# Output projection of a vision transformer kernel: one PSUM bank per token tile instead of per image

## The chip, the cores and the metric

The kernel runs on one core of one Trainium2 chip. The metric is the device time in microseconds (us) of one execution. The runs shown are three, and one further execution was taken with the hardware profiler.

## The reference, cut to what matters

```python
# 64 images, 196 tokens of 192 channels, 12 heads of 16
h = patches(x) @ Wp.T + bp
q, k, v = (split_heads(h @ W.T + b) for W, b in ((Wq, bq), (Wk, bk), (Wv, bv)))
score = sigmoid(einsum('bhif,bhjf->bhij', q, k) / sqrt(192) + bias)
attn = einsum('bhij,bhjf->bihf', score, v)
h = layernorm(h + attn.reshape(b, n, 192) @ Wo.T + bo)
xn = rms_norm(h) * norm_weight
logits = einsum('sd,btd->bst', normalised_slots, l2_normalize(xn))
dispatch, combine = softmax(logits, over tokens), softmax(logits, over slots)
y = einsum('btd,bst->bsd', xn, dispatch)
y = gelu(y @ fc1[s] + fc1_bias) @ fc2[s] + fc2_bias     # per slot, 64 slots
out = layernorm(h + einsum('bsd,bst->btd', y, combine))
```

The change touches one place: the sum `h + attn @ Wo.T`, before `bo` is added and before the first layernorm.

## The kernel before, in words

The images go through the first stage in 32 pairs. All engines run the stage as a pipeline written out by hand: each engine has its own list of steps, and semaphores tie them together. Channels lie on partitions in this stage. Channels 0 to 127 of both images of a pair are in `hM`, 128 partitions by 392 columns (196 tokens of image 0, then of image 1). The other 64 channels are in `hL`: image 0 on partitions 0 to 63, image 1 on 64 to 127, 196 columns. The attention result has the same layout in PSUM: `ps_g[3]` holds the main 128 channels, `ps_g[2]` the 64 others. ScalarE copies them into `aTM` (`main_out`, line 869, signals `aM_ready`) and `aTL` (`rest_out`, line 873, signals `aL_ready`).

The output projection (`o_proj`, lines 569 to 596) turns this round: tokens on partitions, 98 at a time (a token tile; an image has two), 192 channels along the row. In PSUM it adds up three things: `h` itself, brought over by products with the identity matrix; the main channels of the attention times `wo_s`; and the other channels times `wo_l`. It uses two banks, `ps_g[0]` and `ps_g[2]`, one for each image, with both token tiles side by side. The 64 last channels of `h` come by four ordinary matmuls with a 64 by 64 identity (line 581), the 128 others by four transposes (line 585). Then follow four matmuls of line 590 and four of line 594. A matmul of fp32 data shows in the trace as two instructions, a transpose as one. `ps_g[2]` is also the bank that `attend_rest` fills, so `o_proj` may write it only once ScalarE's copy is out of it, which is `aL_ready`.

Within a pair, TensorE's `step` (lines 604 to 634) runs six groups of scores (line 534), and between them the other work: the attention of the pair before (lines 550 and 565), scores, `o_proj` of the pair before, scores, `tok_rest` (line 471) of the pair ahead, scores, `values` (lines 515 and 520), scores, `qk` (lines 478 and 482), scores, attention, and `tok_main` (line 461). ScalarE turns each group of scores into sigmoids (line 845, two instructions), which TensorE must wait for before it writes the next group, as they share four banks. Between the first and the second group of a pair ScalarE runs `main_out` and `rest_out`; behind the second it runs `h_main` (line 852), which overwrites `hM` and therefore waits for `tr_done`, the signal that `o_proj` has done its transposes. VectorE's `residual` (line 1152) waits for `o_done`, adds `bo` to the two banks and writes `rt`, four rows of 192 for each partition, in the order image, then token tile; SyncE stores `rt` to DRAM. The sums then go through `row_moments` and what follows it, while `values` of a later pair waits for `r_ready` before it writes the two banks again. The projection of the last pair is run inside the next stage (line 738), behind the first transposes of that stage (line 667).

Later stages: the slots (lines 656 to 733), the experts, for which 74 MB of weights are loaded (lines 374 and 380), and the combination with the last layernorm.

Of the kernel before, what the change touches and what calls it, by code (L numbers as in the profile page):

```python
# [20 lines left out]
ALU = mybir.AluOpType  # L21
ACT = mybir.ActivationFunctionType
AX_X = mybir.AxisListType.X

NB, NTOK, D = 64, 196, 192
# [3 lines left out]
TT = 2  # L29
TP = NTOK // TT  # L30
# [10 lines left out]
MAIN = 128  # L41
# [104 lines left out]
def vit_tower(nc, x, wp, bp, attn_bias, wqk, wqk_lo, bqk, masks, wv, wv_lo, bv, wo, wo_lo, bo, slots, scale, w1, b1, w2, b2,  # L146
# [5 lines left out]
    with ExitStack() as ctx:  # L152
# [6 lines left out]
        def bank(i, n=1):  # L159
            return psum[:, i * BANK:(i + n) * BANK]  # L160
# [3 lines left out]
        ident = keep.take(128, 128)  # L164
# [31 lines left out]
        wv_s, wv_l, wo_s, wo_l = (p1.take(128, D) for _ in range(4))  # L196
        hM = [p1.take(128, TWO) for _ in range(2)]
        hL = [p1.take(128, NTOK) for _ in range(2)]
# [5 lines left out]
        aTM, aTL = p1.take(128, TWO), p1.take(128, NTOK)  # L204
        bv_b, bo_b = (p1.take(TP, TT, D) for _ in range(2))
        nw_b = p1.take(TP, D)
        zeros, idle_c = p1.take(128, 128), p1.take(128, 1)
        rt = [p1.take(TP, 4, D) for _ in range(2)]
# [46 lines left out]
        ps_g = [bank(4 + g) for g in range(4)]  # L255
# [5 lines left out]
        def tiles(b, p, n):  # L261
            return b[0:p, 0:2 * n].rearrange("p (t n) -> p t n", t=2)
# [177 lines left out]
        def _(pe):  # L440
            mm, tr = nc.tensor.matmul, nc.tensor.transpose
# [58 lines left out]
            def rows_of(g):  # L500
                return tiles(ps_g[g], TP, D)

            def cols(i, t):
                return slice(i * NTOK + t * TP, i * NTOK + t * TP + TP)
# [63 lines left out]

            def o_proj(p):

                pe.wait_ge(aM_ready, p.n + 1)
                pe.wait_ge(aL_ready, p.n + 1)
                if isinstance(p.n, int) and p.n == IMG2 - 1:
                    pe.wait_ge(r_ready, NB - 3)
                else:
                    pe.wait_ge(q01_ready, p.n + 2)
                banks = [rows_of(g) for g in (0, 2)]
                for t in range(TT):
                    for i in range(2):
                        rows = slice(64 * i, 64 * i + 64)  # L580
                        mm(banks[i][:, t, MAIN:D], hL[p.par][rows, t * TP:(t + 1) * TP], ident[rows, rows],
                           start=t == 0, stop=False)
                for i in range(2):
                    for t in range(TT):
                        last = mm(banks[i][:, t, 0:MAIN], hM[p.par][:, cols(i, t)], ident, start=False, stop=False,
                                  is_transpose=True)
                last.then_inc(tr_done, 1)
                for i in range(2):
                    for t in range(TT):
                        mm(banks[i][:, t, :], aTM[:, cols(i, t)], wo_s, start=False, stop=False)  # L590
                for t in range(TT):
                    for i in range(2):
                        rows = slice(64 * i, 64 * i + 64)
                        last = mm(banks[i][:, t, :], aTL[rows, t * TP:(t + 1) * TP], wo_l[rows, :], start=False,  # L594
                                  stop=t == TT - 1)
                last.then_inc(o_done, 1)

            def slots_transposed():
# [5 lines left out]
            def step(p, first=False, next_too=True, second_too=True):  # L604
# [7 lines left out]
                if not first:  # L612
                    o_proj(prv(p))
# [122 lines left out]
            attend_rest(at(IMG2 - 1))  # L736
            pe_step(Step(0, 0))
            o_proj(at(IMG2 - 1))
            route(pe, pe_step, 1)

# [89 lines left out]
        def _(act):  # L830
            fn = nc.scalar.activation
# [38 lines left out]

            def rest_out(p):
                act.wait_ge(attL_done, p.n + 1)
                fn(aTL, ps_g[2][:, 0:NTOK], ACT.Copy).then_inc(aL_ready, 1)

            def step(p, first=False, next_too=True):
                ahead = nxt(p)
                sigmoid(p, 0, 0, first)
                if not first:
                    main_out(prv(p))
                    rest_out(prv(p))  # L880
                sigmoid(p, 0, 1, first)
                if next_too:
                    h_main(ahead)
                sigmoid(p, 0, 2, first)
                if next_too:
                    h_rest(ahead)
                sigmoid(p, 1, 0, first)
                sigmoid(p, 1, 1, first)
                if next_too:
                    k_out(ahead)  # L890
                sigmoid(p, 1, 2, first)
# [89 lines left out]
            act_step(Step(-1, RING - 1))  # L981
            main_out(at(IMG2 - 1))
            rest_out(at(IMG2 - 1))
            for n in range(ROOTS_AT):
                act_step(Step(n // RING, n % RING))
# [131 lines left out]
        def _(dve):  # L1117
            v = nc.vector
# [26 lines left out]
            def residual(p, early=False):  # L1145

                dve.wait_ge(o_done, p.n + 1)
                if not early:
                    dve.wait_ge(r_out[p.par], 16 * p.half)
                    dve.wait_ge(kept, 2 * p.n - 2)  # L1150
                for i, g in enumerate((0, 2)):
                    v.tensor_tensor(rt[p.par][:, TT * i:TT * i + TT, :], tiles(ps_g[g], TP, D), bo_b,  # L1152
                                    ALU.add).then_inc(r_ready, 1)

            def row_moments(p):

# [34 lines left out]
            def step(p, first=False, early=False, next_too=True):  # L1191
                if not first:
                    residual(prv(p), early)
                    finish(prv(p))
                if next_too:
                    v_out(nxt(p))
                    q_out(nxt(p))
# [119 lines left out]
            for k in range(KT):  # L1317
                last = v.tensor_scalar(slwT[:, k, :], ps_g[1][0:KP, k * NS:(k + 1) * NS], nw_c[:, k:k + 1], None,
                                       ALU.mult)
            last.then_inc(slwT_ready, 1)  # L1320
            dve_step(Step(-1, RING - 1))
            residual(end)
            for n, late in enumerate((None, row_moments, weighted_rows, row_squares)):
                dve_step(Step(n // RING, n % RING))
# [133 lines left out]
```

## Time and profile before

| what | us |
|---|---|
| median of three runs | 1241.46 (1237.91 to 1241.86) |
| profiled execution, its own time | 1230.05 |
| span of the profile | 1228.3 |
| TensorE busy | 1177.7 (96% of the span) |
| ScalarE busy | 687.8 (56%) |
| VectorE busy | 489.8 (40%) |
| line 581, one pass | 0.247, pairs of them at once |
| line 585, one transpose | 0.273 |

The span runs from the first to the last instruction of the profile. Instructions of TensorE overlap, so the mean time of one is longer than the distance to the next; the cost of a group is read from starts. "PEld" is the loading of weights, which runs beside the matmuls, and "issue" is time in which an engine waited for nothing that the profile shows.

### The profile page before, as it was taken

The page shows a single profiled execution, that of the slowest core. Times are in us where ns is not written, and L with a number is a line of the kernel's source. Part 1 is how long each engine was busy: PE and PEld are TensorE (multiplying, and loading weights), DVE is VectorE, ACT ScalarE, POOL GpSimd, SP SyncE. Part 2 cuts the span into 40 slices and gives each one's busy share as a digit, 9 for nine tenths or more (in the row PEclk, how much of TensorE's full clock was granted, in tenths as well). Part 3 has the DMA queues.
Part 4 walks back from the last instruction along what each step waited for, and adds up shares of the span by engine and source line. Part 5 has one row for each costly group of instructions (what it writes and reads, how often), then busy time and mean ns, then how long its engine had stood idle before and what let it go on. Part 6 is the DMA issues. An engine that isn't in the chain of part 4 may idle for free.

```text
span 1228.3 us, 32121 instructions
## 1 busy us (share of the span) xinstructions
PE 1177.7 (96%) x12430; PEld 802.9 (65%) x12430; DVE 489.8 (40%) x1685; ACT 687.8 (56%) x1232; POOL 96.8 (8%) x236
## 2 busy tenths in 40 slices
PE   7899999999999999999999999998999899998996
PEld 4566667666666667666666676675666466666764
DVE  1134322433243323432343224347888322222665
ACT  1455545555555555555555455568999633332576
POOL 1000000000000000000000000000000111110663
PEclk8899999999999999999999999998999999999998
DMA  5112111221112111211121111016561599998796
GB/s 188 41 51 89 59 49 49 67 80 49 49 59 88 49 49 52 95 49 49 49 88 59 49 49 59 11 51 201 209 212 50 215 422 421 421 421 324 215 275 202
DMA packets 50605, 161.68 MB, mean 132 GB/s; under 512 B 6038, under 2 KB 28480, under 8 KB 38400
## 3 DMA queue, kind: packets, MB, share of 16 engines
q1 hardware_dynamic: 32960, 148.27, 33.0%
q10 hardware_dynamic: 17600, 12.78, 3.3%
q8 instruction: 32, 0.52, 0.2%
q14 instruction: 13, 0.11, 0.0%
HBM read 138.61 MB, written 22.41 MB: 131 GB/s over the span
## 4 chain that ended last, share of the span: by engine, by line
PE 79%; ACT 11%; issue 3%; DMA 3%; ACTq 2%; SPq 1%; DVE 1%; POOL 0%; DVEq 0%; POOLq 0%
PE psum L534 13%; PE psum L461 11%; PE psum L550 7%; PE psum L478 6%; PE psum L471 6%; PE psum L778 4%; ACT arena L1036 4%; PE psum L482 4%; PE psum L515 4%; PE psum L590 3%; PE psum L565 3%; PE psum L752 3%; DMA arena<-in_w 2%; PE psum L594 2%; PE psum L520 2%
## 5 line engine op out<-in xcount | busy, mean ns | idle before, releaser
L845 ACT ACTIVATE arena<-psum,arena 98x784 f32<-98x784 f32 x384 | 329.9, 912 | 273.7 <-PE psum L534 273.7
L534 PE MATMUL psum<-arena 32*98 32x196 f32 x3072 | 177.5, 344 | 6.4 <-ACT arena L845 6.4
L1152 DVE TENSOR_TENSOR arena<-psum,arena 98x384 f32<-98x384 f32 x64 | 32.7, 553 | 371.7 <-PE psum L594 371.7
L534 PEld LDWEIGHTS psum<-arena 32*98 32x98 f32 x3072 | 114.8, 159 | 66.4 <-issue 56.7
L461 PE MATMUL psum<-arena 128*128 128x392 f32 x384 | 135.6, 501 | 1.0 <-DVE arena L1136 1.0
L461 PEld LDWEIGHTS psum<-arena 128*128 128x128 f32 x384 | 70.4, 190 | 56.1 <-issue 9.3
L550 PE MATMUL psum<-arena 98*32 98x196 f32 x2048 | 98.4, 331 | 0.0
L1136 DVE TENSOR_SCALAR arena<-psum,arena 64x392 f32<-64x392 f32 x64 | 43.4, 678 | 103.0 <-PE psum L482 102.5
L550 PEld LDWEIGHTS psum<-arena 98*32 98x32 f32 x2048 | 60.0, 109 | 30.6 <-issue 16.2
L478 PE MATMUL psum<-arena 128*128 128x392 f32 x192 | 73.4, 518 | 5.9 <-DVE arena L1128 5.9
L471 PE MATMUL psum<-arena 128*64 128x196 f32 x768 | 72.5, 338 | 0.7 <-ACT arena L852 0.7
L861 ACT ACTIVATE arena<-psum,arena 64x392 f32<-64x392 f32 x64 | 37.4, 584 | 63.5 <-PE psum L482 63.1
L994 ACT ACTIVATE arena<-psum 128x768 f32<-128x768 f32 x32 | 26.0, 812 | 76.9 <-PE psum L759 76.8
L778 PE MATMUL psum<-arena 128*64 128x192 f32 x768 | 68.5, 326 | 0.5 <-issue 0.5
L1071 POOL COPY arena<-arena 98x8 f32 x32 | 10.1, 314 | 741.4 <-DVE arena L1164 741.4
L778 PEld LDWEIGHTS psum<-arena 128*64 128x64 f32 x768 | 55.9, 136 | 17.0 <-issue 10.6
L471 PEld LDWEIGHTS psum<-arena 128*64 128x64 f32 x768 | 52.4, 138 | 18.2 <-issue 8.2
L1128 DVE TENSOR_TENSOR arena<-psum,arena 98x384 f32<-98x384 f32 x64 | 32.7, 553 | 58.7 <-PE psum L520 34.9
L478 PEld LDWEIGHTS psum<-arena 128*128 128x128 f32 x192 | 34.2, 191 | 32.8 <-issue 8.8
L807 PE MATMUL psum<-arena 98*98 98x192 f32 x256 | 49.2, 334 | 6.1 <-ACT arena L1036 3.8
L1036 ACT ACTIVATE arena<-psum,arena 98x192 f32<-98x192 f32 x128 | 54.5, 505 | 0.6 <-ACT arena L1036 0.5
L752 PE MATMUL psum<-arena 128*64 128x384 f32 x256 | 49.8, 509 | 5.1 <-DMA arena<-in_w 3.1
(126 smaller groups left out, 1744.0 us busy)
## 6 DMA issues: line engine op xcount, KB each, us to landing
arena<-in_w SPq DMA_DIRECT2D x64, 1152.0 KB, 14.8
arena<-in_x SPq DMA_DIRECT2D x31, 1176.0 KB, 5.2
arena<-residual_rows SPq DMA_DIRECT2D x64, 294.0 KB
residual_rows<-arena SPq DMA_DIRECT2D x32, 294.0 KB
out<-arena ACTq DMA_DIRECT2D x32, 294.0 KB
slot_outputs<-arena ACTq DMA_DIRECT2D x32, 96.0 KB, 7.2
arena<-slot_outputs SPq DMA_DIRECT2D x64, 48.0 KB, 3.9
arena<-in_x SPq DMA_DIRECT2D x2, 588.0 KB, 4.5
```

The costliest lines, as they stand in the source:

```text
L461: last = mm(ps_g[1][:, 0:TWO], wp_s[:, k, 0:MAIN], xs[p.par][:, k].rearrange("p i n -> p (i n)"), start=k == 0, stop=k == PK - 1)
L471: last = mm(ps_g[1][64 * i:64 * i + 64, 0:NTOK], wp_s[:, k, MAIN:D], xs[p.par][:, k, i, :], start=k == 0, stop=k == PK - 1)
L478: return mm(ps_g[g][:, 0:TWO], wqk_s[:, 128 * m:128 * m + 128], hM[p.par], start=True, stop=False)
L482: return mm(ps_g[g][:, i * NTOK:(i + 1) * NTOK], wqk_l[rows, 128 * m:128 * m + 128], hL[p.par][rows, :], start=False, stop=stop)
L515: mm(rows_of(g)[:, t, :], hM[p.par][:, cols(i, t)], wv_s, start=t == 0, stop=False)
L534: last = mm(ps_sc[0:TP, c, t * NTOK:(t + 1) * NTOK], k_s[rows, cols(i, t)], qm[p.par][g][rows, i * NTOK:(i + 1) * NTOK], start=True, stop= ...
L550: last = mm(ps_g[3][32 * c:32 * c + 32, i * NTOK:(i + 1) * NTOK], v_pair(p, i, c, a, t), sigM[i][:, c, a, t, :], start=a == 0 and t == 0, ...
L752: mm(bank(2 * j.par + half)[64 * s:64 * s + 64, 0:F // 2], yst[j.par][:, s, :], w1_s[j.n % WRING][:, s, half, :], start=True, stop=False)
L778: last = mm(bank(6)[64 * s:64 * s + 64, 0:D], hidT[j.par][:, k, 64 * s:64 * s + 64], w2_s[j.n % WRING][:, s, k, :], start=k == 0, stop=k = ...
L807: mm(bank(2 * i.ring + e)[0:TP, t * D:(t + 1) * D], dg[i.ring][:, n, :], rq[i.ring][:, n, :], start=t == 0, stop=False)
L845: fn(dst.rearrange("p a t n -> p a (t n)"), ps_sc[0:TP, strips, 0:TWO], ACT.Sigmoid, bias=abias, scale=float(D) ** -0.5).then_inc(sig_done, 1)
L1036: last = fn(ob[i.ring][:, t, :], summed(i, t), ACT.Identity, bias=nm4[i.ring][:, t:t + 1], scale=rs4[i.ring][:, t:t + 1])
```

## The change

In `o_proj` the two banks now belong to the two token tiles, and each holds both images. The last 64 channels of both images come by one transpose of all 128 rows of `hL` for each token tile, with an output of two runs of 64 columns, 192 apart. The order becomes: transposes of the first tile, its matmuls of line 590, transposes of the second tile, its matmuls of line 590, then the four matmuls of line 594. The wait for `aM_ready` moves behind the first three transposes and the one for `aL_ready` ahead of the second tile. Line 594 now takes its rows from the half of `aTL` that belongs to the token tile, so `rest_out` copies `ps_g[2]` in four pieces of 64 partitions by 98 columns, two of which go to the other half of the partitions. `residual` reads a bank per token tile and writes `rt` in the same layout as before.

```diff
--- before.py
+++ after.py
@@ -568,31 +568,30 @@
 
             def o_proj(p):
 
-                pe.wait_ge(aM_ready, p.n + 1)
-                pe.wait_ge(aL_ready, p.n + 1)
                 if isinstance(p.n, int) and p.n == IMG2 - 1:
                     pe.wait_ge(r_ready, NB - 3)
                 else:
                     pe.wait_ge(q01_ready, p.n + 2)
                 banks = [rows_of(g) for g in (0, 2)]
                 for t in range(TT):
+                    if t == 1:
+                        pe.wait_ge(aL_ready, p.n + 1)
+                    mm(banks[t][:, :, MAIN:D], hL[p.par][:, t * TP:(t + 1) * TP], ident, start=True, stop=False,
+                       is_transpose=True)
                     for i in range(2):
-                        rows = slice(64 * i, 64 * i + 64)
-                        mm(banks[i][:, t, MAIN:D], hL[p.par][rows, t * TP:(t + 1) * TP], ident[rows, rows],
-                           start=t == 0, stop=False)
+                        last = mm(banks[t][:, i, 0:MAIN], hM[p.par][:, cols(i, t)], ident, start=False, stop=False,
+                                  is_transpose=True)
+                    if t == 0:
+                        pe.wait_ge(aM_ready, p.n + 1)
+                    else:
+                        last.then_inc(tr_done, 1)
+                    for i in range(2):
+                        mm(banks[t][:, i, :], aTM[:, cols(i, t)], wo_s, start=False, stop=False)
                 for i in range(2):
                     for t in range(TT):
-                        last = mm(banks[i][:, t, 0:MAIN], hM[p.par][:, cols(i, t)], ident, start=False, stop=False,
-                                  is_transpose=True)
-                last.then_inc(tr_done, 1)
-                for i in range(2):
-                    for t in range(TT):
-                        mm(banks[i][:, t, :], aTM[:, cols(i, t)], wo_s, start=False, stop=False)
-                for t in range(TT):
-                    for i in range(2):
-                        rows = slice(64 * i, 64 * i + 64)
-                        last = mm(banks[i][:, t, :], aTL[rows, t * TP:(t + 1) * TP], wo_l[rows, :], start=False,
-                                  stop=t == TT - 1)
+                        rows = slice(64 * t, 64 * t + 64)
+                        last = mm(banks[t][:, i, :], aTL[rows, i * TP:(i + 1) * TP], wo_l[rows, :], start=False,
+                                  stop=i == 1)
                 last.then_inc(o_done, 1)
 
             def slots_transposed():
@@ -870,7 +869,11 @@
 
             def rest_out(p):
                 act.wait_ge(attL_done, p.n + 1)
-                fn(aTL, ps_g[2][:, 0:NTOK], ACT.Copy).then_inc(aL_ready, 1)
+                for t in range(TT):
+                    for i in range(2):
+                        last = fn(aTL[64 * t:64 * t + 64, i * TP:(i + 1) * TP],
+                                  ps_g[2][64 * i:64 * i + 64, t * TP:(t + 1) * TP], ACT.Copy)
+                last.then_inc(aL_ready, 1)
 
             def step(p, first=False, next_too=True):
                 ahead = nxt(p)
@@ -1148,9 +1151,9 @@
                 if not early:
                     dve.wait_ge(r_out[p.par], 16 * p.half)
                     dve.wait_ge(kept, 2 * p.n - 2)
-                for i, g in enumerate((0, 2)):
-                    v.tensor_tensor(rt[p.par][:, TT * i:TT * i + TT, :], tiles(ps_g[g], TP, D), bo_b,
-                                    ALU.add).then_inc(r_ready, 1)
+                rows = rt[p.par].rearrange("p (i t) d -> p t i d", t=TT)
+                for t, g in enumerate((0, 2)):
+                    v.tensor_tensor(rows[:, t], tiles(ps_g[g], TP, D), bo_b, ALU.add).then_inc(r_ready, 1)
 
             def row_moments(p):
 
```

## Rows read from the trace of the kernel before

**Rows 1.** The page: busy time of the engines, and TensorE's granted clock in slices.

```profile
PE 1177.7 (96%) x12430; PEld 802.9 (65%) x12430; DVE 489.8 (40%) x1685; ACT 687.8 (56%) x1232; POOL 96.8 (8%) x236
...
PEclk8899999999999999999999999998999999999998
```

**Rows 2.** The waits, 60 to 800 us: who waited for whom, total us, times, longest.

```profile
DVE arena L1152 <- PE psum L594: 359.1, 30, 12.1
...
PEld psum L534 <- ACT arena L845: 8.0, 28, 0.3
```

**Rows 3.** The chain of waits, 398 to 432 us: start us, us, what.

```profile
400.06 0.85 PE psum L534 x16
...
408.86 1.33 PE psum L565 x32
...
411.05 0.49 PE psum L581 x8
411.54 0.57 PE psum L585 x4
412.11 1.30 PE psum L590 x8
413.41 0.83 PE psum L594 x8
...
424.91 0.85 PE psum L534 x16
```

**Rows 4.** Timeline of PE in windows of under 0.1 us: start us, us, instructions still running.

```profile
411.47 0.31 PE L585 MATMUL psum<-arena 128*98 128x128 f32 x1
...
411.73 0.38 PE L585 MATMUL psum<-arena 128*98 128x128 f32 x2
411.95 0.33 PE L590 MATMUL psum<-arena 128*98 128x192 f32 x1
...
413.09 0.32 PE L590 MATMUL psum<-arena 128*98 128x192 f32 x1
413.34 0.40 PE L594 MATMUL psum<-arena 64*98 64x192 f32 x1
```

**Rows 5.** Timeline, 400 to 430 us: start us, us, instruction [idle before it].

```profile
399.76 1.18 ACT L861 ACTIVATE arena<-psum,arena 64x392 f32<-64x392 f32 x2 [1.60 <-PE psum L482]
...
409.15 0.50 ACT L869 ACTIVATE arena<-psum 128x392 f32<-128x392 f32 x1
...
410.26 0.33 ACT L873 ACTIVATE arena<-psum 128x196 f32<-128x196 f32 x1 [0.62 <-PE psum L565]
410.97 0.42 PEld L581 LDWEIGHTS psum<-arena 64*98 64x98 f32 x8 [0.26 <-issue]
...
411.11 1.72 ACT L845 ACTIVATE arena<-psum,arena 98x784 f32<-98x784 f32 x2 [0.52 <-PE psum L534]
...
412.72 0.59 ACT L852 ACTIVATE arena<-psum,arena 128x392 f32<-128x392 f32 x1
...
415.15 1.72 ACT L845 ACTIVATE arena<-psum,arena 98x784 f32<-98x784 f32 x2 [1.84 <-PE psum L534]
...
417.16 0.59 PEld L534 LDWEIGHTS psum<-arena 32*98 32x98 f32 x16 [0.28 <-ACT arena L845]
...
421.16 2.24 PE L478 MATMUL psum<-arena 128*128 128x392 f32 x6
```

**Rows 6.** A window (us, busy (x) of PE, PEld, DVE, ACT, POOL, clock, DMA); line 478.

```profile
389.00:414.00 25.00, 25.00 (x296) 17.05 (x292) 8.81 (x28) 13.58 (x19) 0.51 (x2) 1.00 0.17 60
...
22.82 2.98 PE L478 MATMUL psum<-arena 128*128 128x392 f32 x4 [5.93 <-DVE arena L1128]
```

**Rows 7.** Timeline, 805 to 850 us: after the last output projection.

```profile
824.72 0.88 ACT L938 ACTIVATE arena<-psum 96x392 f32<-96x392 f32 x2
...
829.23 0.89 PE L680 MATMUL psum<-arena 96*64 96x196 f32 x8
...
843.23 0.35 SPq L374 DMA_DIRECT2D arena<-in_w  x1
```

## The prediction

> **What bounds the kernel now.** I read the page first: TensorE is busy for 96% of the span and its granted clock is at least 0.9 from the third slice on [rows 1]. Busy time alone does not say that TensorE sets the end, so I then took the waits between 60 and 800 us, the first stage of the kernel, where the change lies. In the 30 image pairs of this stretch the other engines wait for TensorE (VectorE's residual for 359 us), while TensorE's weight loads wait 8.0 us for the sigmoids and for no other engine [rows 2]. Last the chain of waits of one pair: it stays on TensorE, and two successive first score groups lie 424.91 - 400.06 = 24.85 us apart, as in all steady pairs [rows 3]. So a microsecond that TensorE no longer needs in the output projection is a microsecond off each pair, as long as nothing else becomes late.
>
> The stage that changes is four pieces of that chain: 0.49 us for the eight instructions of line 581 (four 64-column matmuls, each an fp32 matmul of two passes), 0.57 for the four transposes, 1.30 for the eight passes of line 590, 0.83 for those of line 594: 3.19 us [rows 3].
>
> **Part 1, the last 64 channels by transposes.** Removed: the four 64-column matmuls, 0.49 us. Added: two more transposes of 128 rows by 98 columns with 128 columns moving, which is the shape of line 585. What one costs is read from starts [rows 4]: the first starts at 411.47, the third at 411.73, and line 590 begins at 411.95, after the fourth. The last two take 0.22, so 0.11 each up to the next start; with 0.11 for the second too, 0.48 - 0.33 = 0.15 is left for the first. The first one is dearer because nothing runs while its weights load; after the change too there is one such first transpose. So the two new ones cost 0.22 us, and the pair saves 0.49 - 0.22 = 0.27 us.
>
> TensorE also pauses when the tile shape changes: line 590 starts its last pass at 413.09 and line 594 its first at 413.34, 0.25 us later, against 0.16 within line 590, (413.09 - 411.95)/7 [rows 4]. Before, the order was 32 rows, 64, 128, 64, 32; now it is 32, 128, 64, 32. The change of shape that goes is already inside the 0.49 us and is not counted again.
>
> **Part 2, the new order.** The stage runs three transposes, two matmuls, three transposes, two matmuls, and then the four of line 594. Matmul after transpose costs nothing extra (the 0.11 above). Transpose after matmul occurs nowhere in this shape; I bound it by nothing and by one shape pause, 0.25 - 0.16 = 0.09 us, and take nothing, because the opposite step is free. A gain from the order itself I exclude: the passes already follow each other at one pace. Line 594's matmuls still come in neighbours on rows 0 to 63 and 64 to 127 into two banks; they stay at 0.83. The sum for a pair is 0.27, worked with unrounded starts 0.275 us.
>
> **Part 3, the waits.** Two waits move into the middle of TensorE's queue. A wait that is already met costs nothing there: line 565 begins with such waits and its 32 instructions take 1.33 us, eight groups at 0.17 [rows 3]. The wait for aM_ready is met: the copy that signals it ends at 409.65 and is needed at about 411.35 [rows 5]. The wait for aL_ready now stands behind five operations: 0.15 + 2 x 0.11 + 4 x 0.16 = 1.02 us after the stage starts at 410.98, at 412.0. Queued behind it are all of the second tile's work and, through tr_done and o_done, ScalarE's next copy and VectorE's residual.
>
> **Part 4, ScalarE's four copies in place of one.** The one copy of 196 columns takes 0.33 us, one of 392 takes 0.50 [rows 5]; that is 0.84 ns a column, so 98 columns take 0.25. Two copies of half the partitions that shift partitions follow each other without overlap, 1.18 us for two of 0.58, whereas the full-height sigmoids overlap by 0.1 [rows 5]. With overlap the four take 0.70 us, without it 1.05, and at the price of the old copy each 1.34. I take 1.05, since the new copies are of the half-height kind: from 410.26 to 411.31. A semaphore from ScalarE reaches TensorE's next start in about 0.28 us (the idle time before the scores at 417.16, [rows 5]), so the second tile could start at 411.6 and is due at 412.0. Covered, with 0.4 us left; even at 1.34 it is just on time. The sigmoid behind the copies starts at about 411.33 instead of 411.11 and its pair ends at 413.05; the next scores, due at 410.98 + 2.91 = 413.89, need it by 413.6. Covered by 0.55 us. ScalarE has 1.84 us idle before the following sigmoid [rows 5], where the delay ends.
>
> tr_done comes later: the last transpose ends near 412.5 instead of 412.1, while the copy that waits for it starts at 412.72 and then at about 412.95. VectorE's two additions keep their size, only their rows in rt are strided; VectorE is idle for 359.1/30 = 12 us before them [rows 2]. Both at nothing; if either cover were gone, the next late thing would be tok_rest, which waits for that ScalarE copy and starts 1.7 us after it ends.
>
> **The two ends of the stage.** There are 32 output projections. The first runs at about 63 us and all others after 85 us, all at 0.9 or more [rows 1]; the last falls into the slot stage, where the ScalarE copies that follow it (line 938) start at 824.72 and their result is needed by line 680 at 829.23 [rows 7]: 0.7 us more of ScalarE is hidden. The weight loads that later set the pace are first issued at 843.23 [rows 7], behind the end of this stage, so they move with it.
>
> **The sum.** 32 x 0.275 = 8.8 us. Against the profiled execution, 1230.05 us with a span of 1228.3, that gives 1221.2. The median of the runs shown is 1241.46, 0.9% above the profiled one; I take the same saving off it: 1232.7 us.
>
> **The rivals.** First, **the split output stalls the transposes**, the case on the other side. The two new transposes write [98, 2, 64] with runs 192 columns apart; no matmul in the trace writes two runs. Its place is the first operation on each bank. At the least it costs nothing. At the most I price it as a whole two-pass matmul of line 590, 2 x 0.16 = 0.33 us in place of 0.11: 0.43 more for a pair, less 0.275 gained, 0.155 x 32 = 5.0 us slower, 1246.5. It decides from 0.11 + 0.275/2 = 0.25 us a transpose. Against it: each run is 64 neighbouring words, and the pace of line 585 is that of its moving columns. 5%. The Trainium skill, PSUM — Partial Sum Buffer, Specifications (TRN2), says that any access pattern that is not contiguous slows matmuls significantly; by that rule this case would hold, and no row of before tests it.
>
> Second, **ScalarE takes over**: the four copies take over 1.45 us, so that the wait for aL_ready lasts. At 0.40 us each they end at 411.86, TensorE starts at 412.15, and 0.15 of 0.275 us is lost: 4.0 us gained, 1237.5. Its price at the extreme I leave at no net change, 1241. For it: the wait is new in mid-queue. Against: a copy of twice the width takes 0.33. With partial stalls of the first rival (a transpose at 0.2 us gives back 0.18 us of the 0.275, 3 us gained), this group has 9%.
>
> Third, **the clock**. It is 1.00, the 2.4 GHz level, across a pair that holds four transposes [rows 6]; now there are six, 0.70 of 24.6 us. At the 1.2 GHz level, which the start-up shows, four passes of line 478 take 2.98 us, 0.75 each, and at full clock six take 2.24, 0.37 each [rows 5, 6]: half the clock, twice the time. Should the engine fall there in these stages, 2.9 us of work would double, 32 x 2.9 = 93 us slower. 1%. The Trainium skill, TensorE: Matmul & The Clock Gate, Part 4: PE-mode transpose, says that transposes do not count as busy for the clock in the same way; the row shows full clock with two thirds of them.
>
> **How the numbers follow.** 0.3% is 3.7 us, about what a measurement of this kernel can tell from no change. The forecast has 85%, the second group 9%, the first rival 5%, the clock 1%. Faster by over 0.3%: 0.86, with the few small stalls that leave more than 3.7 us. Within: 0.08. Slower: 0.06. The range: the fastest run shown, 1237.91, less 8.8 is 1229.1, and since one execution of the same kernel came in 0.9% lower I go to 1227; upward, the second rival with 4.0 us gained and the 0.09 us pause per pair (2.9 us lost) end near 1237.5; I take 1238.
>
> **What would show it.** In the changed kernel's timeline: 22 instructions of TensorE in the stage in place of 28 (six transposes, 16 passes), the stage 2.91 us from first start to the next scores, and pairs 24.58 us apart; the hL transposes 0.11 us before their neighbour; four copies within about 1.05 us, and no idle time of TensorE in front of the second tile's transposes. A wait of TensorE or its weight loads for ScalarE's four copies would make the second rival true; a start-to-start of 0.25 us or more behind the hL transposes the first; pairs still 24.85 us apart would prove the whole sum wrong.

## The result and the profile after

Over eleven runs each, the changed kernel takes 1224.86 us (median, 1222.81 to 1231.57) and the kernel before 1232.86 us (1230.34 to 1241.86). The ratio is 0.9932 with a 95% interval of 0.9907 to 0.9958: 0.7% faster. The forecast was 1241.46 - 8.8, a ratio of 0.9929. So the size of the change came as worked out, but the time itself lies 7.8 us under the 1232.7 us forecast and 2.1 us under the range of 1227 to 1238, because the median from which the 8.8 us were taken fell by 8.6 us with more runs. Runs of one kernel differ here by how long TensorE is granted only 1.2 GHz, and since the step that failed hangs on that, the sections below speak of it. Where a ratio is given, executions more than 1.5% above the fastest of their kernel are left out of it.

The chain of waits of the changed kernel, as in [rows 3], start us, us, what:

```profile
397.29 0.85 PE psum L534 x16
...
421.87 0.85 PE psum L534 x16
```

A pair now takes 421.87 - 397.29 = 24.58 us, against 24.85. The timeline of one output projection in it (start us, us, instruction, idle before it) answers to [rows 4] and [rows 5]:

```profile
407.35 0.92 PE L534 MATMUL psum<-arena 32*98 32x196 f32 x16
407.49 1.03 ACT L874 ACTIVATE arena<-psum 64x98 f32<-64x98 f32 x4 [0.61 <-PE psum L565]
...
408.20 0.31 PE L579 MATMUL psum<-arena 128*98 128x128 f32 x1
...
408.36 0.38 PE L582 MATMUL psum<-arena 128*98 128x128 f32 x2
...
408.54 1.72 ACT L844 ACTIVATE arena<-psum,arena 98x784 f32<-98x784 f32 x2
408.57 0.81 PE L589 MATMUL psum<-arena 128*98 128x192 f32 x4
...
409.22 0.27 PE L579 MATMUL psum<-arena 128*98 128x128 f32 x1
...
409.33 0.38 PE L582 MATMUL psum<-arena 128*98 128x128 f32 x2
...
409.55 0.81 PE L589 MATMUL psum<-arena 128*98 128x192 f32 x4
410.15 0.59 ACT L851 ACTIVATE arena<-psum,arena 128x392 f32<-128x392 f32 x1
...
410.29 0.90 PE L593 MATMUL psum<-arena 64*98 64x192 f32 x8
411.12 0.59 PEld L534 LDWEIGHTS psum<-arena 32*98 32x98 f32 x16 [0.25 <-issue]
```

Line 579 is the transpose of `hL`, with the split output. It takes 0.16 us to the next start where it is the first of the stage and 0.11 us in the second tile, like any other transpose. The stage lasts 411.12 - 408.20 = 2.92 us, against 3.19; forecast were 2.91. There is no idle time in front of the second tile (four passes of line 589 at 0.16 us each lie between 408.57 and 409.22), and the four copies take 1.03 us; forecast were 1.05. The granted clock of such a stretch, as in [rows 6], is unchanged with six transposes in a pair:

```profile
389.00:414.00 25.00, 25.00 (x292) 16.98 (x288) 9.09 (x32) 14.50 (x23) 0.51 (x2) 1.00 0.19 63
```

Yet the two profiled spans differ by 4.3 us only, 1228.3 against 1224.0, and not by 8.8. One of the places where the rest went lies near the start of the slot stage. Here are a wait of TensorE, and windows of the changed kernel (us, then busy time and instructions of PE, PEld, DVE, ACT and POOL, then clock, DMA share, GB/s):

```profile
844.46 0.59 PE L704 MATMUL psum<-arena 98*128 98x98 f32 x2 [2.12 <-DVE arena L1280]
```

```profile
835.00:840.00 5.00, 4.23 (x39) 2.72 (x36) 4.79 (x23) 4.35 (x13) 0.19 (x1) 1.00 0.40 116
840.00:845.00 5.00, 2.88 (x24) 1.93 (x23) 2.47 (x12) 4.92 (x12) 0.00 (x0) 0.88 1.03 349
845.00:850.00 5.00, 4.71 (x27) 3.16 (x26) 2.60 (x10) 4.73 (x15) 0.00 (x0) 0.50 0.91 307
850.00:855.00 5.00, 5.00 (x27) 3.50 (x24) 4.21 (x19) 3.06 (x9) 0.00 (x0) 0.50 0.66 244
```

The third figure from the end, 1.00, 0.88, 0.50, 0.50, is the clock: it falls to the 1.2 GHz level behind a wait of 2.12 us, in a window in which TensorE has only 2.88 us of work in 5. The kernel before has the same wait 6 us later, and its clock falls there too, but less:

```profile
845.00:850.00 5.00, 3.51 (x32) 2.36 (x32) 2.48 (x11) 4.94 (x11) 0.00 (x0) 1.00 1.00 342
850.00:855.00 5.00, 3.53 (x24) 2.41 (x26) 3.82 (x14) 4.92 (x16) 0.00 (x0) 0.80 0.93 306
```

Over the whole run the mean clock of the changed kernel was 0.980, that is 1224 x 2 x 0.020 = 49 us at the low level, and that of the kernel before 0.988, or 29 us. In the steady pairs there is none of it in either kernel.

### The profile page after: what moved, and what is told of

The parts are those of the page before. It is cut to its first block, busy times and chain, and to the rows that moved or that the text cites. A ratio compares the mean times of both kernels' runs of the same rounds, so it can differ in the third digit from the quotient of the medians.

```text
span 1224.0 us, 31801 instructions
## 1 busy us (share of the span) xinstructions
PE 1174.9 (96%) x12238; PEld 798.6 (65%) x12238; DVE 490.0 (40%) x1685; ACT 709.4 (58%) x1328; POOL 97.1 (8%) x236
## 4 chain that ended last, share of the span: by engine, by line
PE 80%; ACT 10%; issue 3%; DMA 3%; ACTq 1%; DVE 1%; SPq 1%; POOL 0%; DVEq 0%; POOLq 0%
PE psum L534 13%; PE psum L461 11%; PE psum L550 7%; PE psum L478 6%; PE psum L471 6%; PE psum L777 4%; ACT arena L1039 4%; PE psum L482 4%; PE psum L515 4%; PE psum L589 3%; PE psum L565 3%; PE psum L751 3%; DMA arena<-in_w 2%; PE psum L593 2%; PE psum L520 2%
```

## The experiments

Nine of the fifteen runs below were executed once; they are read by the time of a steady pair, which repeats within 0.01 to 0.02 us in every profile. Six were executed several times and are read by their medians: after_timed, a_fill, b_fill, a_fill2, a_early_bv and a_fill_early.

**Is it the path of hL and nothing else?** Both kernels without the last 64 channels of `h` (the rows of line 590 or 589 then open the banks):

```diff
-  before: mm(banks[i][:, t, MAIN:D], hL[p.par][rows, ...], ident[rows, rows], ...)   x4
-  after:  mm(banks[t][:, :, MAIN:D], hL[p.par][:, ...], ident, ..., is_transpose=True)   x2
```

> Leaves out the last 64 channels of h in the residual (the four 64-column matmuls), in the kernel before; line 590's matmuls go first. Theory (the whole gain is the hL path: 0.49 us out, 0.22 in): a pair takes 24.86 - 0.44 = 24.4 us, and exactly as much as in a_no_hl, within 0.03. Rival (the new order, the banks or one tile shape less also give or take something): the two differ by 0.05 us or more.

> Leaves out the last 64 channels of h in the changed kernel (the two transposes of hL); line 589's matmuls go ahead of the transposes of each tile. Theory: 24.585 - 0.2 = 24.4 us a pair, the same as b_no_hl within 0.03. Rival: the difference of 0.27 us between the two kernels stays in part, so a_no_hl is 0.05 us or more away from b_no_hl.

Measured, from the chains of waits, first b_no_hl and then a_no_hl:

```profile
395.09 0.85 PE psum L534 x16
...
419.49 0.85 PE psum L534 x16
```

```profile
393.09 0.85 PE psum L534 x16
...
417.49 0.85 PE psum L534 x16
```

24.40 us in both. Leaving out the four small matmuls takes 0.45 us off a pair, leaving out the two transposes 0.18, and the difference is the whole 0.27 us; banks, waits and copies together give nothing and cost nothing. The order is tested only in part, since in a_no_hl the matmuls of each tile go ahead of its transposes. The runs took 1222.91 and 1241.00 us all the same, with equal pairs: the mean clock was 0.980 in one and 0.957 in the other.

**What does one transpose with the split output cost?**

```diff
+ mm(banks[t][:, :, MAIN:D], hL[...], ident, start=True, stop=True, is_transpose=True)
  mm(banks[t][:, :, MAIN:D], hL[...], ident, start=True, stop=False, is_transpose=True)
```

> The changed kernel with each transpose of hL issued twice. Theory (0.11 us each, split output free): a pair takes 24.585 + 0.22 = 24.80 us. Rival (the split output stalls a second time behind its like): 25.0 us or more.

```profile
400.07 0.85 PE psum L534 x16
...
424.88 0.85 PE psum L534 x16
```

A pair takes 24.81 us, 0.22 for two: 0.11 each. The first rival is out. By the Trainium skill, PSUM — Partial Sum Buffer, Specifications (TRN2), an output that is not contiguous should slow a matmul significantly; the two runs of 64 words here do not, and the measurement of 0.11 us decides.

**How much does the place of the waits hide?**

```diff
+ pe.wait_ge(aM_ready, p.n + 1)
+ pe.wait_ge(aL_ready, p.n + 1)
  for t in range(TT):
-     if t == 1:
-         pe.wait_ge(aL_ready, p.n + 1)
```

> The changed kernel with both waits (aM_ready, aL_ready) ahead of the stage, as in the kernel before. Theory (the four copies end 0.3 us after TensorE could start the stage, and the new place of the wait hides that): copies end 1.03 us after they begin, TensorE follows 0.28 us later, so the stage starts 0.6 us later, a pair takes 25.2 us, the run 18 to 19 us more than the changed kernel. Rival (the place of the waits does not matter): 24.58 us.

The timeline of a_waits_first:

```profile
410.26 1.02 ACT L872 ACTIVATE arena<-psum 64x98 f32<-64x98 f32 x4 [0.61 <-PE psum L565]
411.31 1.72 ACT L842 ACTIVATE arena<-psum,arena 98x784 f32<-98x784 f32 x2
411.35 0.13 PEld L579 LDWEIGHTS psum<-arena 128*98 128x98 f32 x1 [0.63 <-issue]
411.38 0.29 PE L579 MATMUL psum<-arena 128*98 128x128 f32 x1 [0.34 <-issue]
```

The stage starts 0.40 us late, at 411.38 instead of the 410.98 of [rows 5], and a pair takes 24.96 us, 0.38 more; 0.6 had been expected. The direction was right and the price too high: TensorE begins to load weights 0.07 us after the last copy ends at 411.28, not 0.28 us. The 0.28 in [rows 5] was in the main the pause for the new tile shape, which is 0.25 to 0.26 us where nothing is waited for and comes anyway. Note that the profile puts the wait down to "issue" here, although it is ScalarE that is waited for.

Then the copies were made longer, first by cutting each in two of 49 columns:

```diff
- last = fn(aTL[64 * t:64 * t + 64, i * TP:(i + 1) * TP], ...)
+ for c in range(2):
+     last = fn(aTL[64 * t:64 * t + 64, i * TP + 49 * c:i * TP + 49 * c + 49], ...)
```

> The changed kernel with each of ScalarE's four copies cut in two of 49 columns: eight at about 0.225 us, 1.8 us in all instead of 1.03. Theory (TensorE follows a copy's end within 0.05 us, as a_waits_first showed; the 0.28 us that the prediction used was a pause for the tile shape): the second tile starts 0.28 us late, a pair takes 24.87 us. Rival (0.28 us from semaphore to start, as predicted): 0.5 us late, 25.1 us.

```profile
407.10 1.25 ACT L875 ACTIVATE arena<-psum 64x49 f32<-64x49 f32 x8 [0.61 <-PE psum L565]
```

The expected length, and both expected times with it, missed: the eight take 1.25 us, not 1.8, and the pair stays at 24.58 within 0.01. The two halves of a copy, on the same partitions, overlap by 0.1 us, as the sigmoids do; from one such pair to the next, on other partitions, there is no overlap. So this run tested no wait. With 28 copies of 14 columns, on the kernel a_fill that comes below, it was reached:

```diff
-     for c in range(2):
-         ... 49 columns
+     for c in range(7):
+         ... 14 columns
```

> a_fill with ScalarE's four copies cut into 28 of 14 columns, some 2.5 to 3 us in all. Theory (a copy's end starts TensorE 0.07 us later, and the second tile is due 1.57 us after the first copy starts): a pair takes 24.585 us plus what the copies take beyond 1.50, about 1.0 to 1.5 us more. Rival (0.28 us from the copies' end to TensorE, as predicted): 0.2 us more than that.

The timeline of a_fill_pieces:

```profile
416.64 2.41 ACT L881 ACTIVATE arena<-psum 64x14 f32<-64x14 f32 x28 [0.61 <-PE psum L565]
...
419.10 0.32 PE L579 MATMUL psum<-arena 128*98 128x128 f32 x1 [0.57 <-ACT arena L881]
...
419.26 0.38 PE L582 MATMUL psum<-arena 128*98 128x128 f32 x2
```

The copies take 2.41 us (first start to last end) and a pair 25.36, 0.78 us more. The rule written down gives 2.41 - 1.50 = 0.91, the rival 0.2 more than that; both are too high, the rival by more. Counted to the matmul it fits: the second tile's first transpose is due 409.22 - 407.49 = 1.73 us after the first copy starts. Here it starts after 419.10 - 416.64 = 2.46 us, 0.05 us behind the last copy, and so 0.73 us late. As nothing runs ahead of it, the next one follows after 0.16 us and not 0.11, which makes 0.78. A pair would grow from about 2.41 - 0.78 = 1.63 us of copies on, so the cover of the four copies is some 1.63 - 1.03 = 0.6 us, where the prediction had 0.4.

The opposite is `rest_out` as before, so that two of the four pieces of these channels come from the wrong image and tile:

```diff
- four copies of 64 by 98
+ fn(aTL, ps_g[2][:, 0:NTOK], ACT.Copy).then_inc(aL_ready, 1)
```

> The changed kernel with the one copy of before in place of the four, so that two quarters of the last attention channels are taken from the wrong image and tile. Theory (the four copies are wholly hidden): 24.585 us a pair, no change. Rival (they delay the scores): less than 24.57.

With one copy a pair takes 24.58 us, no less. The four copies cost nothing in a steady pair.

**Where the base comes from.** Three repeats of the two kernels follow, first one execution of each:

> The kernel before, unchanged. Theory (runs differ by how long TensorE is granted the 1.2 GHz level, and that only in the start-up, at the end of the first stage and in the slot stage): a pair takes 24.857 us as ever; each microsecond more at the low level, against the profile of before (32.5 us in all), costs up to 0.5 us. Rival (the whole kernel runs slower or faster by the chip): the pair's time differs.

> The changed kernel, unchanged. Theory: 24.585 us a pair, 0.272 less than before_again, 31 pairs: 8.4 us; what else separates this run from before_again is the time at the 1.2 GHz level, outside the steady pairs. Rival: the steady pairs differ from the first profile.

before_again has 24.85 us a pair as ever, yet a span of 1238.2 us instead of 1228.3, at a mean clock of 0.976 instead of 0.988; after_again has 24.58 and 1222.7 at 0.985. The chip is not the cause: on four chips the kernel before took 1228.5 to 1230.2 us whenever the clock was 0.988. Two runs on the same chip went further: a_eight_copies and a_one_copy, whose pairs are those of the changed kernel, took 1285.31 and 1283.54 us at clocks of 0.920 and 0.921.

> The changed kernel once more, timed in five rounds against before. Theory (31 pairs at 0.272 us and the last one, and nothing else): 8.4 to 8.8 us faster, ratio 0.993, while both medians may lie anywhere between 1222 and 1241 by the time at the 1.2 GHz level. Rival (the four copies or the order cost something outside the steady pairs): under 6 us faster.

Fourteen runs of the changed kernel gave 1234.85 us (1222.83 to 1285.28), 23 of the one before 1236.30 (1228.93 to 1247.79); the ratio is 0.994 (0.9891 to 0.9989). That agrees with the 0.993 expected, but the interval is too wide to tell it from the rival of under 6 us. The medians of all executions differ by only 1.45 us, as 3 of the 14 lie above 1250 us and none of the 23 above 1248. None of the other executions of the unchanged kernel before does either. Whether the change makes such long executions more frequent was not tested, and a mean over many runs would have to count them. The profiled one took 1285.28 us, and its windows show a clock that fell and did not come back in the slot stage:

```profile
785.00:845.00 60.00, 52.65 (x608) 39.65 (x608) 34.13 (x121) 43.86 (x92) 0.89 (x4) 0.95 0.29 91
845.00:880.00 35.00, 35.00 (x182) 23.91 (x182) 19.30 (x75) 24.60 (x71) 0.00 (x0) 0.50 0.49 172
880.00:965.00 85.00, 85.00 (x437) 57.53 (x434) 44.77 (x162) 57.69 (x163) 0.00 (x0) 0.50 0.34 116
```

From 845 to 965 us TensorE is busy without a gap, at half the clock; the 2.4 GHz level comes back only after 1020 us, where the experts begin. Against after_again this span is 60.8 us longer, with 205 - 37 = 168 us more at the low level (span times twice the missing clock): 0.36 us lost for each. For before_again against before it is 9.9 us for 30: 0.33.

Then TensorE was given idle matmuls in the two waits that the falls follow, one in the last step of the first stage and one in the slot stage, both behind ScalarE's square roots (lines 893 to 899 of the kernel before), which stand between two table loads of 1.28 us. The falls do not follow every time: a wait of 1.6 us in the last step is in the profiles of both kernels, and only in that of the changed one does the clock fall behind it (0.71 in the window 800 to 805 us).

```diff
-                pe.wait_ge(en_ready, p.n + 1)
                 if later(p, 1):
                     pe.wait_ge(comb_ready, p.n)
+                if isinstance(p.n, int) and p.n == 3:
+                    keep_busy(5, 11)
+                pe.wait_ge(en_ready, p.n + 1)
...
+                if not next_too:
+                    pe.wait_ge(q2_ready, IMG2)
+                    pe.wait_ge(k2_ready, IMG2)
+                    keep_busy(5, 8)
                 scores(p, 0, 1)
```

> The changed kernel with TensorE kept at work in its two long waits for ScalarE's square roots: 8 idle matmuls in the last step of the first stage, 11 in the slot stage ahead of the wait for en_ready. Theory (these waits are what the fall to 1.2 GHz follows, and with it the spread of the base): no fall near 765 us and 800 to 830 us behind the first scores, the slot stage wholly at 2.4 GHz, 3 to 8 us under after_timed. Rival (the fall comes from the slot stage's own load): it still falls there, at another place, no gain.

a_fill takes 1219.32 us (1217.31 to 1220.55, six runs), ratio to before 0.9851 (0.9793 to 0.9908): 15.5 us under the median of after_timed, more than the 3 to 8 expected, as the unfilled runs beside it spent more time at the low level than the first profile of the changed kernel. The timeline of a_fill2, the same kernel, shows the filling (line 445) where the wait was, and its windows the clock held:

```profile
839.60 0.38 PE L702 MATMUL psum<-arena 128*98 128x128 f32 x2
841.15 2.72 PE L445 MATMUL psum<-arena 128*128 128x128 f32 x22 [1.17 <-ACT arena L964]
843.71 0.34 PE L710 MATMUL psum<-arena 98*128 98x98 f32 x2
```

```profile
785.00:845.00 60.00, 55.36 (x650) 42.79 (x651) 34.34 (x123) 45.44 (x95) 0.88 (x4) 1.00 0.30 99
845.00:880.00 35.00, 32.24 (x288) 21.95 (x286) 29.29 (x114) 34.17 (x106) 0.00 (x0) 1.00 0.68 230
```

> The kernel before with the same idle matmuls as a_fill (8 in the last step of the first stage, 11 in the slot stage). Theory (the level of before was set by falls to 1.2 GHz behind those two waits, the effect of the change by the pairs alone): a narrow spread near 1228, and a_fill2 of the same call 8.4 to 8.8 us below it, 0.7%. Rival (the change also alters how often the clock falls): the distance is not 8 to 9 us once the falls are gone, or before stays at 1232 to 1241 with the filling.

> a_fill again, on the chip of b_fill. Theory: 1219 to 1220, and 8.4 to 8.8 us under b_fill. Rival: as told for b_fill.

With the waits filled, and both on one chip, the kernel before takes 1229.92 us (1228.40 to 1231.52, twelve runs) and the changed one 1219.92 (1218.28 to 1222.95, six). The ratios to the unfilled kernel before are 0.9939 (0.9913 to 0.9965) and 0.9856 (0.9818 to 0.9894). So the kernel before is also narrower with its waits filled: a spread of 3.1 us, where its unfilled runs on that chip went from 1229.03 to 1244.21. The distance of 10.0 us is 1.2 to 1.6 above the 8.4 to 8.8 expected from the pairs, so that forecast missed. The surplus lies outside the steady pairs, which take 24.86 and 24.58 us as ever; the first scores of b_fill's profile start 1.6 us later than those of a_fill2's. What of it belongs to the change stays open.

**A version that beats both.** In the start-up TensorE waits 5 to 6 us for VectorE, which waits for all constants although it needs only `bv`:

```diff
-  for tile, src in (..., (mask_c, masks)):
+  for tile, src in (..., (mask_c, masks), *bv_rows):
       sp.dma_start(tile, src).then_inc(qk_in, 16)
...
-  dve.wait_ge(const_in, CONSTS)
   v_out(at(0))
   q_out(at(0))
+  dve.wait_ge(const_in, CONSTS)
```

> The changed kernel with the two small loads of bv moved ahead of the images' second load, and VectorE waiting for them instead of for all constants. Theory (TensorE's 5 us wait in the start-up ends on these loads, and the engine falls to 1.2 GHz after it): first scores 5 to 8 us earlier, and as much off the whole. Rival (the other constants hold up the first scores all the same): under 2 us.

> Both edits on the changed kernel. Theory: the sum of the two, 8 to 15 us under after_timed. Rival: one of them only.

With the early load alone, the median is 1218.66 us (1211.72 to 1276.39, eleven runs; ratio 0.9855, 0.9805 to 0.9905), the spread as wide as without it. With both, 1211.45 us (1210.06 to 1212.76, six runs): ratio 0.9789 (0.9732 to 0.9846), the fastest of all. The early load gives 1219.32 - 1211.45 = 7.9 us on the filled kernel, and the first scores start 24.6 instead of 33.4 us after the start in the two profiles, 8.8 us earlier where 5 to 8 were expected. The sum of the two edits was put at 8 to 15 us under after_timed and is 23.4, mostly because the filling was worth more than expected.

## Why the prediction was right in its size and wrong in its time

- **Part 1** (0.49 us out, 0.22 us in): the difference of 0.27 us is as measured, and b_no_hl and a_no_hl are equal. Each side is 0.04 us smaller when it is left out (0.45 and 0.18); a second transpose of the same kind costs 0.11 us, as forecast (a_twice_hl).
- **Part 2** (the order costs nothing, line 593 stays at 0.83 us): as measured; a transpose behind a matmul costs nothing either, which had been bounded by 0.09 us.
- **Part 3** (both waits covered): right, but by 0.6 us and not 0.4. The step that gave 0.28 us from ScalarE to TensorE read a tile-shape pause as a delay of the signal; it is 0.07 us to the weight load in a_waits_first and 0.05 in a_fill_pieces.
- **Part 4** (1.05 us for four copies): 1.03, and hidden. The reason given, "since the new copies are of the half-height kind", was too wide: half-height copies on the same partitions overlap (a_eight_copies); it is the step to other partitions that does not.
- **The rivals**: the split output costs nothing; ScalarE never takes over; the clock in the pairs stays at 1.00. By the Trainium skill, TensorE: Matmul & The Clock Gate, Part 4: PE-mode transpose, transposes do not count as busy for the clock in the same way; that has no effect here at 0.7 us of transposes in a pair.
- **The sum**: 8.8 us forecast, 8.0 between the medians, 0.68% (0.42 to 0.93) by the ratio. Its size was right, also against the profiles: 31 pairs at 0.27 are 8.4 us.
- **The step that failed** is "I take the same saving off it: 1232.7 us". It put the base at the median of three runs, 1241.46, and treated the profiled 1230.05 as an outlier that moves only the range's lower end. Eleven runs of before have 1232.86, and the other eight lie between 1230.34 and 1234.48. The prediction had itself worked out 1221.2 us from the profiled execution, yet ended its range at 1227, with that execution as the reason and no sum; 1224.86 lies between the two. The profiled run ran at a clock of 0.988, and later runs of before at 1240 us have 0.975 to 0.977. The clocks of the first three are not known, so that they were high for this reason is likely and not shown. The profile of before also showed where the clock can fall, TensorE's idle time of 1.6 us before line 534 at 806 us and of 2.11 us before line 705 at 850 us, but these waits were not read for what the clock does behind them. A base between the profiled time and the three runs would have given 1221 to 1233 as the centre, with a range that reached below 1221.

That falls behind these two waits cause the spread between runs is shown, since filling both removes it in both kernels; which of the two does more was not tested. Why a fall is short in one run and lasts to the end of the stage in another was not tested.

## What to carry to other kernels

Bringing 64 channels of two images over by one full-height transpose beats two fp32 matmuls of 64 columns with an identity (0.11 us against 0.49/2 = 0.25), and a transpose is one instruction where the matmul is two; count by starts, not by mean durations. A wait moved behind work that is ready hides the cost of finer copies on another engine; measure its cover by putting the wait back. Before taking a time off a median of few runs, look at what separates the runs: here it was two waits of TensorE. Filled with 19 idle matmuls in all they gave 7.5 us on the kernel before (1237.38 to 1229.92), about as much as the change, and 15.5 on the changed one.

## What was not expected of the hardware

- After a wait of 2.12 us the granted clock fell to the 1.2 GHz level and stayed there in after_timed through all 120 us of the windows from 845 to 965, although TensorE then had no gap at all; 60.8 us were lost. Three other single runs of changed kernels have the same low stretch (mean clock 0.920 to 0.922). With eleven idle matmuls, 2.72 us, in that wait and eight in the one before, no execution of the five filled runs shows it.
- ScalarE's copies of 64 by 98 follow each other at 0.26 us when the partitions change, with no overlap, whereas two of 64 by 49 on the same partitions overlap by 0.1 us, and 28 of 14 columns take 2.41 us, 0.09 us each. By the Trainium skill, ScalarE: Activation LUTs, What ACT_TABLE_LOAD costs, back-to-back instructions overlap by about 93 ns; in the trace the copies on the same partitions do so, and those that change partitions do not.
- TensorE's weight load follows the end of a ScalarE copy within 0.07 us. Between two groups of different tile shape it starts about 0.25 us late without any wait; in a_waits_first, where a change of shape and a wait for ScalarE fall together, the two did not add up.
